# Chosen rows of an expert layer: stationary gate weights from a GpSimd ring, and a mask on the transposed gate product

## The chip, the cores and the metric

The kernel runs on one core of a Trainium2 chip. The metric is the time of one execution on the device in microseconds. Engines are named as in the profile: PE is TensorE's matmul, PEld its weight load, DVE is VectorE, ACT is ScalarE, POOL is GpSimd, SP is the engine that issues most transfers.

## The reference

Two blocks of a model work on 2 x 1024 rows of 128 numbers. The second block ends in a mixture of 160 experts with 64 hidden units each; every row has 8 chosen experts. What matters here is:

```python
h1 = jax.nn.silu(jnp.einsum('th,eih->eti', x, w_gate))
h1w = h1 * combine.T[:, :, None]
routed = jnp.einsum('eti,ehi->th', h1w, w_down)
```

`combine` is the weight of a chosen expert and zero elsewhere.

## The kernel before

The 160 experts stand in W as 80 pairs (NP), so that one 128x128 tile holds the gate weights of two experts with 64 hidden units each, and another their down weights. Of the 16 row tiles, 6 are computed "dense": every pair of experts on all of their rows, in 160 steps of 384 columns. A step is gate (L1847), silu (ScalarE, L752), weighting (VectorE, L1295) and down (L1853). G1 = 60 of the steps come ahead of the stage of the chosen rows, the other 100 behind it.

The other 10 row tiles (NS) are computed by chosen rows. Their rows are scattered by GpSimd (L519) into a table in memory, sorted by pair of experts, in 160 slot tiles of 128 rows (NTL); within a tile the rows of the first expert of the pair come first, then those of the second. Four tiles make a batch (QB), 40 batches in all (NBT). pair_at holds for each slot tile the column in W of its pair; TensorE's queue loads four of these numbers into registers (load_pairs, L1878) and uses them as addresses (L1875). MK holds two masks for each slot tile: which rows belong to the first expert and which to the second.

A batch b passes, in this order: a transfer into XSB (L396, ring of 4); four transposes on TensorE (inputs_T, L1885) and ScalarE's eviction into xsT (L540); the gate product (slot_gate, L1894) with the rows as the stationary operand and a part of W at a register's address as the moving one, so that rows come out on partitions and hidden units on columns, in bank 2; silu into SIb (slot_silu, L773); the mask (slot_mask, L1351), one operation on 512 columns into HMb; four transposes (hidden_T, L1903) into bank 3 and their eviction into hTb (L1359); the down product (slot_down, L1912) with the hidden rows as the stationary operand; ScalarE's eviction into Yb (outputs), and the store. VectorE has besides two slot weights (slot_weight, L1363) in each round: operations on two SBUF tiles of 160 columns with an accumulated result. GpSimd has nothing to do in the stage; at its end it gathers the results (L531).

Each engine's order is written out by hand. TensorE's round k is: inputs_T(k), slot_gate(k-1), hidden_T(k-2), slot_down(k-3). ScalarE's is inputs_T(k), slot_silu(k-1), outputs(k-3). The first batches are laced into the last dense steps ahead of the stage (g = G1-4 on), and the first gates of the next dense steps into the last rounds.

Of the kernel before, what the change touches and what calls it, by code (L numbers as in the profile page):

```python
# [13 lines left out]
P = 128  # L14


def two_block_layer_kernel(
# [60 lines left out]
    with es:  # L78
        def sb(name, shape, dt, stack=es):
            return stack.enter_context(nc.sbuf_tensor(name, shape, dt))  # L80
# [41 lines left out]
        slots = sb("slots", [P, NTL + 1], F32)  # L122
        ones = sb("ones", [P, P], F32)
        spare_i = sb("spare_i", [P, NS * TOPK], I32)
        spare = sb("spare", [P, NS, TOPK], F32)
# [6 lines left out]
        zeros = sb("zeros", [P, 512], F32, ph0)  # L132
        rank_tmp = sb("rank_tmp", [P, P], F32, ph0)
        ss = sb("ss", [P, NG, GT * 32], F32, ph0)
        rt = sb("rt", [P, NG, GT * 32], F32, ph0)
# [54 lines left out]
        MT = sb("MT", [P, DC * DW], F32, ph1)  # L190
        MK = sb("MK", [P, NTL, 2], F32, ph1)
        hTb = sb("hTb", [P, 2, QB * P], F32, ph1)
# [22 lines left out]
        wk = sb("wk", [P, NS, TOPK], F32, ph1)  # L215
        junk = sb("junk", [P, 4, NE], F32, ph1)
        ph1.close()
# [4 lines left out]
        def mid(n):  # L222
# [19 lines left out]
        xsT = HT[:, 0:T // 2].rearrange("p (s n) -> p s n", s=2)  # L242
        SIb = HT[:, T // 2:T].rearrange("p (s n) -> p s n", s=2)
        HMb = XT[:, T - 2 * QB * P:T].rearrange("p (s n) -> p s n", s=2)
        Yb = w_raw[:, :, :, :, :].rearrange("p s a b n -> p s (a b n)")
# [14 lines left out]
            "res_dve g_pe s_act m_dve d_pe "  # L260
            "xsl0 xsl1 xsl2 xsl3 tx_pe tx_act gx_pe sb_act hm_dve th_pe th_dve dn_pe y_act yst0 yst1 yst2 yst3 y_zero "
            "wk_dve yg0 yg1 yg2 yg3 yg4 yg5 add_dve mt_act mt_dve fo_pe fo_dve stored"
# [194 lines left out]
        def _(pool):  # L457
# [21 lines left out]
            for g in range(NG):  # L479
                pool.wait_ge(S["r1_dve"], g // CB + 1)  # L480
                for t in range(GT * g, GT * g + GT):
# [7 lines left out]
            nc.gpsimd.iota(slot_i[:, :], pattern=[[P, NTL + 1]], base=0, channel_multiplier=1)  # L489
            nc.gpsimd.iota(spare_i[:, :], pattern=[[-P, NS * TOPK]], base=0, channel_multiplier=0)  # L490
            pool.drain()
            nc.gpsimd.tensor_copy(spare[:, :, :].rearrange("p t k -> p (t k)"), spare_i[:, :])
            nc.gpsimd.affine_select(out=rank_tmp[:, :], in_=rank_tmp[:, :], compare_op=ALU.is_gt, fill=0.0,
                                    base=0, pattern=[[1, P]], channel_multiplier=-1)
# [3 lines left out]
                                    base=0, pattern=[[-1, P]], channel_multiplier=1)  # L498
            pool.drain()
            nc.gpsimd.tensor_copy(rank_own[:, :], rank_tmp[:, :]).then_inc(S["rank_pool"], 1)  # L500
            pool.wait_ge(S["qkv_act"], NT)
# [13 lines left out]
            for t in range(NS):  # L515
                if t % NRS == 0:
                    pool.wait_ge(S["rows_dve"], t // NRS + 1)
                for k in range(TOPK):
                    pool.indirect_dma_start(  # L519
                        out=xs_dram, out_offset=bass.IndirectOffsetOnAxis(ap=rows_i[:, t, k:k + 1], axis=0),  # L520
                        in_=XN[:, TS0 + t, :], in_offset=None).then_inc(S["scattered"], 16)

            pool.wait_ge(S["y_zero"], 16)
# [14 lines left out]
        def _(act):  # L538
# [230 lines left out]
            def slot_silu(b):  # L769
                act.wait_ge(S["gx_pe"], b + 1)  # L770
                if b >= 2:
                    act.wait_ge(S["hm_dve"], b - 1)
                nc.scalar.activation(SIb[:, b % 2, :], bank(2), ACT.Silu).then_inc(S["sb_act"], 1)  # L773

# [5 lines left out]

            for k in range(NBT + 3):
                if k < NBT:
                    inputs_T(k)
                if 1 <= k < NBT + 1:
                    slot_silu(k - 1)
                if k > NBT:
                    silu(G1 + k - NBT - 1)
                if k >= 3:
                    outputs(k - 3)

            for g in range(G1 + 2, G2):
                silu(g)
# [5 lines left out]
        def _(dve):  # L798
# [518 lines left out]
            def tile_masks():  # L1317
                dve.wait_ge(S["tab_pe"], 1)
                nc.vector.tensor_copy(pair_at[:, :], bank(7)[:, 0:NTL])
                odd = bank(7)[:, NTL:2 * NTL]  # L1320
                TT(MK[:, :, 0], slots[:, 0:NTL], odd, ALU.is_lt)
                TT(MK[:, :, 1], slots[:, 0:NTL], odd, ALU.is_ge).then_inc(S["tab_dve"], 1)

            def residual(g):
# [3 lines left out]
                if g == 2 * NG - 1:  # L1328
                    last.then_inc(S["res_dve"], 1)

            for g in range(AHEAD - 1):
                weigh(g)
            for g in range(G1):
                if g + AHEAD - 1 < G1:
                    weigh(g + AHEAD - 1)
                for n in weights_at(g):
                    if n % 2 == 1:
                        weights(n)
                if g == 2:
                    tile_table()  # L1340
                if g == TABLE_G:
                    tile_masks()
                if 12 <= g < 12 + 2 * NG:
                    residual(g - 12)

            def slot_mask(b):
                dve.wait_ge(S["sb_act"], b + 1)
                if b >= 2:
                    dve.wait_ge(S["th_pe"], b - 1)
                shape = "p (j e i) -> p j e i"  # L1350
                TT(HMb[:, b % 2, :].rearrange(shape, j=QB, e=2), SIb[:, b % 2, :].rearrange(shape, j=QB, e=2),  # L1351
                   MK[:, QB * b:QB * b + QB, :].unsqueeze(3).broadcast_to([P, QB, 2, INTER]), ALU.mult)\
                    .then_inc(S["hm_dve"], 1)

            def hidden_T(b):
                dve.wait_ge(S["th_pe"], b + 1)
                if b >= 2:
                    dve.wait_ge(S["dn_pe"], b - 1)
                nc.vector.tensor_copy(hTb[:, b % 2, :], bank(3)).then_inc(S["th_dve"], 1)  # L1359

            def slot_weight(n):
                t, k = n // TOPK, n % TOPK
                STT(junk[:, n % 4, :], KEY[:, t, :], sel[:, t, k:k + 1], PRS[:, t, :], ALU.is_equal, ALU.mult,  # L1363
                    accum_out=wk[:, t, k:k + 1])

# [12 lines left out]

            for k in range(NBT + 3):
                if 1 <= k < NBT + 1:  # L1380
                    slot_mask(k - 1)
                if 2 <= k < NBT + 2:
                    hidden_T(k - 2)
                if k < NBT:
                    for n in range(2 * k, 2 * k + 2):
                        slot_weight(n)
                if k == NBT + 1:
                    weigh(G1)
                    dve.drain()
                    scale_weights()  # L1390
# [31 lines left out]
        def _(pe):  # L1422
# [465 lines left out]
            def slot_gate(b):  # L1888
                pe.wait_ge(S["tx_act"], b + 1)
                if b >= 1:  # L1890
                    pe.wait_ge(S["sb_act"], b)
                at = pairs(b)
                for j in range(QB):
                    last = MM(bank(2)[:, P * j:P * j + P], xsT[:, b % 2, P * j:P * j + P], Wf[:, bass.ds(at[j], P)],  # L1894
                              start=True, stop=True)
                last.then_inc(S["gx_pe"], 1)

            def hidden_T(b):
                pe.wait_ge(S["hm_dve"], b + 1)
                if b >= 1:  # L1900
                    pe.wait_ge(S["th_dve"], b)
                for j in range(QB):
                    last = TR(bank(3)[:, P * j:P * j + P], HMb[:, b % 2, P * j:P * j + P], ident[:, :])  # L1903
                last.then_inc(S["th_pe"], 1)

            def slot_down(b):
                pe.wait_ge(S["th_dve"], b + 1)
                if b >= 2:
                    pe.wait_ge(S["y_act"], b - 1)
                at = pairs(b)  # L1910
                for j in range(QB):
                    last = MM(bank(4 + b % 2)[:, P * j:P * j + P], hTb[:, b % 2, P * j:P * j + P], Wd[:, bass.ds(at[j], P)],  # L1912
                              start=True, stop=True)
                last.then_inc(S["dn_pe"], 1)
# [21 lines left out]

            for k in range(2, NBT + 3):
                if k < NBT:
# [4 lines left out]
                if k > NBT:  # L1943
                    pe.wait_ge(S["tx_act"], NBT)
                    gate(G1 + k - NBT - 1)
                if k < NBT + 2:
                    hidden_T(k - 2)
                if k >= 3:
                    slot_down(k - 3)

            pe.wait_ge(S["sb_act"], NBT)
            gate(G1 + 2)
            pe.wait_ge(S["th_dve"], NBT)
            gate(G1 + 3)
# [44 lines left out]
```

## Time and profile before

| | |
|---|---|
| median of 3 runs | 727.5 us (727.19 to 730.13) |
| the profiled execution | 727.82 us, its span 726.1 us |
| busy over the span: PE, PEld, DVE, ACT, POOL | 676.7, 392.7, 470.0, 468.8, 185.9 us |
| stage of the chosen rows, first gate to first down behind it | 484.19 to 594.67 us |

Times in the rows are microseconds from the start of the span unless marked ns. Busy time says how long an engine worked, not whether anything waited for it; which wait ends last in a stage is read from the waits and the timeline. A matmul's length in the timeline covers its way through the pipeline, so the distance between starts is what counts.

### The profile page before, as it was taken

How to read it: one execution, taken by the hardware profiler on the slowest of the kernel's cores; microseconds unless marked ns; L12 is line 12 of the kernel's file. 1: busy time of each engine (PE TensorE's matmuls, PEld its weight loads, DVE VectorE, ACT ScalarE, POOL GpSimd, SP SyncE). 2: the span in 40 equal slices, each digit the busy share in tenths (PEclk: the TensorE clock that was granted, in tenths of full speed). 3: DMA queues.
4: the chain of work that ended last, by engine and by line, in shares of the span. 5: the costliest groups of instructions: out<-in, count | busy, mean ns of one | idle time of the engine just before them, and what ended most of it. 6: DMA issues, size and time to landing. Idle time of an engine off the chain costs nothing.

```text
span 726.1 us, 12889 instructions
## 1 busy us (share of the span) xinstructions
PE 676.7 (93%) x4252; PEld 392.7 (54%) x4252; DVE 470.0 (65%) x1255; ACT 468.8 (65%) x665; POOL 185.9 (26%) x209
## 2 busy tenths in 40 slices
PE   5868899999999999799888999999999999999998
PEld 3512222222222222698665666679999985555554
DVE  7778957543846688467535664557777765666764
ACT  4869989899999999477632444446666653333332
POOL 1730000000000000000077777500000007777740
PEclk9969999999999999999999999999999999999999
DMA  8999900000000000001046999976667538888873
GB/s 246 378 308 282 352 31 2 0 1 2 1 1 1 1 1 1 1 1 59 1 137 201 281 265 293 283 223 187 195 192 200 186 129 211 204 203 202 205 195 103
DMA packets 81720, 104.69 MB, mean 144 GB/s; under 512 B 28982, under 2 KB 45654, under 8 KB 81654
## 3 DMA queue, kind: packets, MB, share of 16 engines
q1 hardware_dynamic: 76534, 93.36, 44.0%
q0 software_dynamic: 5120, 10.50, 6.4%
q8 instruction: 36, 0.59, 0.3%
q14 instruction: 30, 0.25, 0.1%
HBM read 70.83 MB, written 43.48 MB: 157 GB/s over the span
## 4 chain that ended last, share of the span: by engine, by line
PE 74%; DVE 13%; ACT 7%; issue 4%; DVEq 1%; POOL 0%; POOLq 0%; ACTq 0%
PE PS L1853 14%; PE PS L1847 14%; PE PS L1496 8%; ACT E L593 6%; PE PS L1894 5%; PE PS L1912 5%; PE PS L1482 3%; PE PS L1885 3%; PE PS L1903 2%; PE PS L1774 2%; PE PS L1545 2%; PE PS L1633 2%; PE PS L1448 2%; PE PS L1623 1%; PE PS L1759 1%
## 5 line engine op out<-in xcount | busy, mean ns | idle before, releaser
L593 ACT ACTIVATE E<-PS 128x1536 f32<-128x1536 f32 x171 | 233.9, 1522 | 16.9 <-PE PS L1482 16.4
L752 ACT ACTIVATE SI<-PS 128x384 f32<-128x384 f32 x160 | 78.4, 490 | 129.1 <-PE PS L1847 118.4
L1496 PE MATMUL PS<-E,VS 128*32 128x512 f32 x1024 | 138.0, 620 | 2.5 <-ACT E L593 1.3
L1295 DVE TENSOR_TENSOR HM<-SI,CWB 128x384 f32<-128x384 f32 x160 | 88.6, 556 | 77.1 <-ACT SI L752 76.4
L1853 PE MATMUL PS<-HM,W 128*128 128x384 f32 x320 | 129.8, 489 | 2.5 <-DVE HM L1295 2.5
L1847 PE MATMUL PS<-XT,W 128*128 128x384 f32 x320 | 129.6, 489 | 0.0
L519 POOL DMA_INDIRECT expert_inputs<-XN,rows_i x80 | 80.5, 1006 | 57.6 <-issue 57.6
L1853 PEld LDWEIGHTS PS<-HM,W 128*128 128x128 f32 x320 | 61.0, 192 | 44.8 <-issue 3.7
L1482 PEld LDWEIGHTS PS<-QT,KT 32*128 32x128 f16 x512 | 16.5, 91 | 114.0 <-ACT E L593 95.3
L1482 PE MATMUL PS<-QT,KT 32*128 32x512 f16 x512 | 67.0, 390 | 11.6 <-ACT E L593 10.1
L1847 PEld LDWEIGHTS PS<-XT,W 128*128 128x128 f32 x320 | 58.1, 191 | 32.5 <-ACT SI L752 0.3
L531 POOL DMA_INDIRECT XN<-expert_outputs,rows_i x32 | 31.2, 975 | 140.7 <-DMA expert_outputs<-w_raw 131.3
L470 POOL COPY VS<-V 128x256 f32<-128x256 f32 x8 | 4.3, 543 | 208.2 <-PE PS L1496 190.2
L1351 DVE TENSOR_TENSOR XT<-HT,MK 128x512 f32<-128x512 f32 x40 | 27.7, 692 | 32.3 <-ACT HT L773 32.3
L540 ACT ACTIVATE w_raw<-PS 128x512 f32<-128x512 f32 x40 | 23.9, 597 | 29.6 <-PE PS L1912 29.6
L1894 PE MATMUL PS<-W,HT 128*128 x320 | 42.5, 276 | 0.1
L1496 PEld LDWEIGHTS PS<-E,VS 128*32 128x32 f32 x1024 | 21.8, 110 | 38.0 <-issue 36.5
L1912 PE MATMUL PS<-W,hTb 128*128 x320 | 42.3, 275 | 0.0
L1894 PEld LDWEIGHTS PS<-W,HT 128*128 128x128 f32 x320 | 39.0, 192 | 0.7 <-issue 0.3
L1912 PEld LDWEIGHTS PS<-W,hTb 128*128 128x128 f32 x320 | 39.0, 192 | 0.3
L540 ACT ACTIVATE W<-PS 128x512 f32<-128x512 f32 (+2 forms) x41 | 22.3, 563 | 20.1 <-PE PS L1774 14.5
L531 POOL DMA_INDIRECT Hn<-expert_outputs,rows_i x32 | 31.5, 985 | 9.8 <-issue 9.8
(293 smaller groups left out, 1000.2 us busy)
## 6 DMA issues: line engine op xcount, KB each, us to landing
CWB<-combine_weights SPq DMA_DIRECT2D x160, 192.0 KB, 4.2
expert_inputs<-zeros SPq DMA_DIRECT2D x8, 1280.0 KB, 14.3
w_raw<-expert_weights SPq DMA_DIRECT2D x40, 256.0 KB, 5.9
Hn<-expert_inputs SPq DMA_DIRECT2D x40, 256.0 KB, 3.1
expert_outputs<-w_raw SPq DMA_DIRECT2D x40, 256.0 KB, 3.2
expert_weights<-in_L_ffn_w_gate_dram SPq DMA_DIRECT2D x4, 1280.0 KB, 9.2
expert_weights<-in_L_ffn_w_down_dram SPq DMA_DIRECT2D x8, 640.0 KB, 8.4
expert_outputs<-zeros SPq DMA_DIRECT2D x1, 5120.0 KB, 17.6
```

The costliest lines, as they stand in the source:

```text
L519: pool.indirect_dma_start(out=xs_dram, out_offset=bass.IndirectOffsetOnAxis(ap=rows_i[:, t, k:k + 1], axis=0), in_=XN[:, TS0 + t, :], in_o ...
L531: pool.indirect_dma_start(out=YG[t % YSLOTS][:, k, :], out_offset=None, in_=y_dram, in_offset=bass.IndirectOffsetOnAxis(ap=rows_i[:, t, k: ...
L540: return nc.scalar.activation(dst, src, ACT.Copy)
L593: nc.scalar.activation(E[:, g % RING, 0:w, :], PS[:, 3 * (g % 2):3 * (g % 2) + w, :], ACT.Exp, scale=SCALE0).then_inc(S["exp_act"], 1)
L752: nc.scalar.activation(SI[:, g % 2, :], gate_bank(g)[:, 0:DW], ACT.Silu).then_inc(S["s_act"], 1)
L1295: TT(HM[:, g % 4, :], SI[:, g % 2, :], CWB[:, w % 4, DW * c:DW * c + DW], ALU.mult)\
L1482: last = MM(bank(3 * (g % 2) + u % 3), KT[r, n, P * k:P * k + P], QT[r, n, CH * c:CH * c + CH], start=True, stop=True)
L1496: last = MM(PS[32 * c:32 * c + 32, 6, :], VS[:, s, k, c, :], E[:, u // 3 % RING, u % 3, :], start=(k == 0), stop=(k == NB - 1), skip_group ...
L1847: MM(gate_bank(g)[:, 0:DW], W[:, w, 0, :], XT[:, DW * c:DW * c + DW], start=True, stop=True)\
L1853: MM(bank(c)[:, 0:DW], W[:, w, 1, :], HM[:, g % 4, :], start=(w == 0), stop=(w == NP - 1), skip_group_check=True).then_inc(S["d_pe"], 1)
L1894: last = MM(bank(2)[:, P * j:P * j + P], xsT[:, b % 2, P * j:P * j + P], Wf[:, bass.ds(at[j], P)], start=True, stop=True)
L1912: last = MM(bank(4 + b % 2)[:, P * j:P * j + P], hTb[:, b % 2, P * j:P * j + P], Wd[:, bass.ds(at[j], P)], start=True, stop=True)
```

## The change

The gate product swaps its operands. GpSimd copies the gate weights of a batch's four tiles out of W, at addresses from registers, into a ring of two slots (WGb, in the place of HMb). TensorE takes these as the stationary operand and xsT as the moving one, so that the product comes out with hidden units on partitions and rows on columns, in banks 2 and 3 in turn. ScalarE's silu writes back into the same bank. The mask is now by column, with another limit for each half of the partitions: a comparison of the column's number (at_slot, its sign turned in the lower half by half_sign) with one number per partition and slot tile (even_to), which is one scalar_tensor_tensor for each slot tile, four for each batch. It writes hTb directly. hidden_T is gone from TensorE and VectorE, and each engine's loop has one round less. Half of the slot weights, 40 of 80, move into the last 40 dense steps ahead of the stage, and one stands in each round.

```diff
@@ GpSimd, setup
+            nc.gpsimd.iota(at_i[:, :], pattern=[[1, P]], base=0, channel_multiplier=0)
+            nc.gpsimd.memset(half_sign[:, :], 1.0)
+            nc.gpsimd.memset(half_sign[INTER:P, :], -1.0)
+            nc.gpsimd.tensor_copy(at_slot[:, :], at_i[:, :])
+            nc.gpsimd.tensor_scalar(at_slot[:, :], at_slot[:, :], 0.5, half_sign[:, 0:1], ALU.add, ALU.mult)
@@ GpSimd, after the scatters
+            regs = [pool.alloc_register(f"stage{i}") for i in range(2 * QB)]
+            pool.wait_ge(S["tab_dve"], 1)
+            pool.wait_ge(S["wev_act"], evicted_by(NGRP - 2)[1])
+            pool.wait_ge(S["wev_dve"], evicted_by(NGRP - 1)[1])
+            for b in range(NBT):
+                mine = regs[QB * (b % 2):QB * (b % 2) + QB]
+                pool.load(mine, pair_at[0:1, QB * b:QB * b + QB])
+                if b >= 2:
+                    pool.wait_ge(S["gx_pe"], b - 1)
+                for j in range(QB):
+                    at = pool.snap(mine[j], min_val=0, max_val=2 * P * (NP - 1))
+                    last = nc.gpsimd.tensor_copy(WGb[:, b % 2, P * j:P * j + P], Wf[:, bass.ds(at, P)])
+                last.then_inc(S["wg_pool"], 1)
@@ ScalarE, slot_silu(b)
-                if b >= 2:
-                    act.wait_ge(S["hm_dve"], b - 1)
-                nc.scalar.activation(SIb[:, b % 2, :], bank(2), ACT.Silu).then_inc(S["sb_act"], 1)
+                nc.scalar.activation(bank(2 + b % 2), bank(2 + b % 2), ACT.Silu).then_inc(S["sb_act"], 1)
@@ VectorE, tile_masks
-                TT(MK[:, :, 0], slots[:, 0:NTL], odd, ALU.is_lt)
-                TT(MK[:, :, 1], slots[:, 0:NTL], odd, ALU.is_ge).then_inc(S["tab_dve"], 1)
+                TT(even_to[:, :], bank(7)[:, NTL:2 * NTL], slots[:, 0:NTL], ALU.subtract)
+                dve.drain()
+                TS(even_to[:, :], even_to[:, :], slots[:, 0:1], half_sign[:, 0:1], ALU.add, ALU.mult)\
+                    .then_inc(S["tab_dve"], 1)
@@ VectorE, the dense steps ahead of the stage
+                if g >= G1 - NBT:
+                    slot_weight(g - G1 + NBT)
@@ VectorE, slot_mask(b)
                 if b >= 2:
-                    dve.wait_ge(S["th_pe"], b - 1)
-                TT(HMb[:, b % 2, :].rearrange(shape, j=QB, e=2), SIb[:, b % 2, :].rearrange(shape, j=QB, e=2),
-                   MK[:, QB * b:QB * b + QB, :].unsqueeze(3).broadcast_to([P, QB, 2, INTER]), ALU.mult)\
-                    .then_inc(S["hm_dve"], 1)
-
-            def hidden_T(b):
-                dve.wait_ge(S["th_pe"], b + 1)
-                if b >= 2:
                     dve.wait_ge(S["dn_pe"], b - 1)
-                nc.vector.tensor_copy(hTb[:, b % 2, :], bank(3)).then_inc(S["th_dve"], 1)
+                for j in range(QB):
+                    n = QB * b + j
+                    last = STT(hTb[:, b % 2, P * j:P * j + P], at_slot[:, :], even_to[:, n:n + 1],
+                               bank(2 + b % 2)[:, P * j:P * j + P], ALU.is_lt, ALU.mult)
+                last.then_inc(S["hm_dve"], 1)
@@ VectorE, a round
-            for k in range(NBT + 3):
+            for k in range(NBT + 2):
                 if 1 <= k < NBT + 1:
                     slot_mask(k - 1)
-                if 2 <= k < NBT + 2:
-                    hidden_T(k - 2)
                 if k < NBT:
-                    for n in range(2 * k, 2 * k + 2):
-                        slot_weight(n)
+                    slot_weight(NBT + k)
@@ TensorE, slot_gate(b)
-                if b >= 1:
-                    pe.wait_ge(S["sb_act"], b)
-                at = pairs(b)
+                if b >= 2:
+                    pe.wait_ge(S["hm_dve"], b - 1)
+                pe.wait_ge(S["wg_pool"], b + 1)
                 for j in range(QB):
-                    last = MM(bank(2)[:, P * j:P * j + P], xsT[:, b % 2, P * j:P * j + P], Wf[:, bass.ds(at[j], P)],
+                    last = MM(bank(2 + b % 2)[:, P * j:P * j + P], WGb[:, b % 2, P * j:P * j + P], xsT[:, b % 2, P * j:P * j + P],
                               start=True, stop=True)
@@ TensorE, a round: hidden_T is gone, slot_down moves up by one batch
-            for k in range(2, NBT + 3):
+            for k in range(2, NBT + 2):
...
-                if k < NBT + 2:
-                    hidden_T(k - 2)
-                if k >= 3:
-                    slot_down(k - 3)
+                slot_down(k - 2)
```

ScalarE's loop is shortened in the same way, with outputs(k-2) in the place of outputs(k-3).

## Rows read from the trace of the kernel before

**Rows 1.** The page: busy us (share of span) xinstructions; a group

```profile
PE 676.7 (93%) x4252; PEld 392.7 (54%) x4252; DVE 470.0 (65%) x1255; ACT 468.8 (65%) x665; POOL 185.9 (26%) x209
...
L752 ACT ACTIVATE SI<-PS 128x384 f32<-128x384 f32 x160 | 78.4, 490 | 129.1 <-PE PS L1847 118.4
```

**Rows 2.** Windows view, the middle of the stage: us, busy by engine, clock, DMA

```profile
500.00:580.00 80.00, 79.99 (x718) 79.47 (x717) 56.45 (x180) 50.33 (x90) 0.00 (x0) 1.00 0.68 196
```

**Rows 3.** Waits from 491 to 587: who for whom, total us, times, longest

```profile
DVE XT L1351 <- ACT HT L773: 27.8, 36, 1.0
...
PEld PS L1885 <- issue: 0.2, 1, 0.2
```

**Rows 4.** Timeline of one round: start us, length us, engine, line, operation

```profile
539.68 0.97 PEld L1894 LDWEIGHTS PS<-W,HT 128*128 128x128 f32 x8
...
540.06 0.37 DVE L1363 SCALAR_TENSOR_TENSOR junk<-KEY,sel,PRS 128x160 f32<-128x160 f32 x1
...
540.36 0.38 DVE L1363 SCALAR_TENSOR_TENSOR junk<-KEY,sel,PRS 128x160 f32<-128x160 f32 x1
540.57 0.47 PEld L1903 LDWEIGHTS PS<-ident,XT 128*128 128x128 f32 x4
...
540.88 0.60 ACT L773 ACTIVATE HT<-PS 128x512 f32<-128x512 f32 x1 [0.24 <-PE PS L1894]
541.01 0.97 PEld L1912 LDWEIGHTS PS<-W,hTb 128*128 128x128 f32 x8
...
541.51 0.69 DVE L1351 TENSOR_TENSOR XT<-HT,MK 128x512 f32<-128x512 f32 x1 [0.76 <-ACT HT L773]
541.90 0.47 PEld L1885 LDWEIGHTS PS<-ident,Hn 128*128 128x128 f32 x4
...
542.34 0.64 PEld L1894 LDWEIGHTS PS<-W,HT 128*128 128x128 f32 x5
```

**Rows 5.** Timeline at the stage's start and end

```profile
478.67 0.69 DVE L1285 COPY W<-PS 128x512 f32<-128x512 f32 x1
...
484.19 1.18 PEld L1894 LDWEIGHTS PS<-W,HT 128*128 128x128 f32 x8
...
486.54 0.97 PEld L1894 LDWEIGHTS PS<-W,HT 128*128 128x128 f32 x8
...
587.53 0.97 PEld L1894 LDWEIGHTS PS<-W,HT 128*128 128x128 f32 x8
...
594.67 0.51 PEld L1853 LDWEIGHTS PS<-HM,W 128*128 128x128 f32 x2
```

**Rows 6.** VectorE on 128 columns, by line: ns min/median/max, starts, form

```profile
L1399 DVE SCALAR_TENSOR_TENSOR X<-XN,wk,X x32: 350/352/353, 611.8 to 688.5; 128x128 f32<-128x128 f32 x32
L1138 DVE TENSOR_TENSOR X<-X,PS x16: 279/286/289, 301.5 to 327.6; 128x128 f32<-128x128 f32 x16
L821 DVE TENSOR_TENSOR rw<-rn x4: 291/292/307, 20.9 to 71.5; 128x128 f32<-128x128 f32 x4
```

**Rows 7.** GpSimd's copy and its arithmetic, by line: ns min/median/max

```profile
L470 POOL COPY VS<-V x8: 400/401/1386, 22.1 to 235.6; 128x256 f32<-128x256 f32 x8
L482 POOL TENSOR_SCALAR XN<-X,mv,ir x16: 785/794/1377, 24.1 to 37.2; 128x128 f32<-128x128 f32 x16
```

**Rows 8.** Register operations in TensorE's queue, by line: ns min/median/max

```profile
L1878 PEldq TENSOR_LOAD <-pair_at x40: 329/418/839, 478.7 to 584.1; - x40
L1875 PEldq FUSED_REGOPS  x80: 150/159/168, 483.7 to 592.2; - x80
L1912 PEldq FUSED_REGOPS  x120: 46/51/51, 490.1 to 592.7; - x120
```

**Rows 9.** GpSimd's scatters by line: ns min/median/max, first and last start

```profile
L519 POOL DMA_INDIRECT expert_inputs<-XN,rows_i x80: 954/958/1452, 362.4 to 465.9; - x80
```

**Rows 10.** Timeline of GpSimd and VectorE from 22 to 24 us

```profile
22.05 1.82 POOL L470 COPY VS<-V 128x256 f32<-128x256 f32 x2 [17.95 <-ACT V L540]
22.35 1.26 DVE L895 TENSOR_TENSOR QK<-QK,rn 128x1024 f32<-128x1024 f32 x1
```

More of the change, by code:

```diff
@@ L123, in two_block_layer_kernel @@
         ones = sb("ones", [P, P], F32)
+        at_slot = sb("at_slot", [P, P], F32)
+        half_sign = sb("half_sign", [P, 1], F32)
         spare_i = sb("spare_i", [P, NS * TOPK], I32)
@@ L133, in two_block_layer_kernel @@
         rank_tmp = sb("rank_tmp", [P, P], F32, ph0)
+        at_i = sb("at_i", [P, P], I32, ph0)
         ss = sb("ss", [P, NG, GT * 32], F32, ph0)
@@ L190, in two_block_layer_kernel @@
         MT = sb("MT", [P, DC * DW], F32, ph1)
-        MK = sb("MK", [P, NTL, 2], F32, ph1)
+        even_to = sb("even_to", [P, NTL], F32, ph1)
         hTb = sb("hTb", [P, 2, QB * P], F32, ph1)
@@ L215, in two_block_layer_kernel @@
         wk = sb("wk", [P, NS, TOPK], F32, ph1)
-        junk = sb("junk", [P, 4, NE], F32, ph1)
+        junk = sb("junk", [P, 8, NE], F32, ph1)
         ph1.close()
@@ L242, in two_block_layer_kernel @@
         xsT = HT[:, 0:T // 2].rearrange("p (s n) -> p s n", s=2)
-        SIb = HT[:, T // 2:T].rearrange("p (s n) -> p s n", s=2)
-        HMb = XT[:, T - 2 * QB * P:T].rearrange("p (s n) -> p s n", s=2)
+        WGb = XT[:, T - 2 * QB * P:T].rearrange("p (s n) -> p s n", s=2)
         Yb = w_raw[:, :, :, :, :].rearrange("p s a b n -> p s (a b n)")
@@ L260, in two_block_layer_kernel @@
             "res_dve g_pe s_act m_dve d_pe "
-            "xsl0 xsl1 xsl2 xsl3 tx_pe tx_act gx_pe sb_act hm_dve th_pe th_dve dn_pe y_act yst0 yst1 yst2 yst3 y_zero "
+            "xsl0 xsl1 xsl2 xsl3 wg_pool tx_pe tx_act gx_pe sb_act hm_dve dn_pe y_act yst0 yst1 yst2 yst3 y_zero "
             "wk_dve yg0 yg1 yg2 yg3 yg4 yg5 add_dve mt_act mt_dve fo_pe fo_dve stored"
@@ L490, in _ @@
             nc.gpsimd.iota(spare_i[:, :], pattern=[[-P, NS * TOPK]], base=0, channel_multiplier=0)
+            nc.gpsimd.iota(at_i[:, :], pattern=[[1, P]], base=0, channel_multiplier=0)
+            nc.gpsimd.memset(half_sign[:, :], 1.0)
+            pool.drain()
+            nc.gpsimd.memset(half_sign[INTER:P, :], -1.0)
             pool.drain()
             nc.gpsimd.tensor_copy(spare[:, :, :].rearrange("p t k -> p (t k)"), spare_i[:, :])
+            nc.gpsimd.tensor_copy(at_slot[:, :], at_i[:, :])
             nc.gpsimd.affine_select(out=rank_tmp[:, :], in_=rank_tmp[:, :], compare_op=ALU.is_gt, fill=0.0,
@@ L787, in _ @@
                     silu(G1 + k - NBT - 1)
-                if k >= 3:
-                    outputs(k - 3)
-            for g in range(G1 + 2, G2):
+                if k >= 2:
+                    outputs(k - 2)
+            for g in range(G1 + 1, G2):
                 silu(g)
@@ L1319, in tile_masks @@
                 nc.vector.tensor_copy(pair_at[:, :], bank(7)[:, 0:NTL])
-                odd = bank(7)[:, NTL:2 * NTL]
-                TT(MK[:, :, 0], slots[:, 0:NTL], odd, ALU.is_lt)
-                TT(MK[:, :, 1], slots[:, 0:NTL], odd, ALU.is_ge).then_inc(S["tab_dve"], 1)
+                TT(even_to[:, :], bank(7)[:, NTL:2 * NTL], slots[:, 0:NTL], ALU.subtract)
+                dve.drain()
+                TS(even_to[:, :], even_to[:, :], slots[:, 0:1], half_sign[:, 0:1], ALU.add, ALU.mult)\
+                    .then_inc(S["tab_dve"], 1)
             def residual(g):
@@ L1329, in residual, with slot_weight @@
                     last.then_inc(S["res_dve"], 1)
+            def slot_weight(n):
+                t, k = n // TOPK, n % TOPK
+                STT(junk[:, n % 8, :], KEY[:, t, :], sel[:, t, k:k + 1], PRS[:, t, :], ALU.is_equal, ALU.mult,
+                    accum_out=wk[:, t, k:k + 1])
             for g in range(AHEAD - 1):
@@ L1348, in slot_mask @@
                 if b >= 2:
-                    dve.wait_ge(S["th_pe"], b - 1)
-                shape = "p (j e i) -> p j e i"
-                TT(HMb[:, b % 2, :].rearrange(shape, j=QB, e=2), SIb[:, b % 2, :].rearrange(shape, j=QB, e=2),
-                   MK[:, QB * b:QB * b + QB, :].unsqueeze(3).broadcast_to([P, QB, 2, INTER]), ALU.mult)\
-                    .then_inc(S["hm_dve"], 1)
-            def hidden_T(b):
-                dve.wait_ge(S["th_pe"], b + 1)
-                if b >= 2:
-                    dve.wait_ge(S["dn_pe"], b - 1)
-                nc.vector.tensor_copy(hTb[:, b % 2, :], bank(3)).then_inc(S["th_dve"], 1)
[L1361 to L1364, printed above, removed]
+                    dve.wait_ge(S["dn_pe"], b - 1)
+                for j in range(QB):
[3 more added lines that the diff above has]
+                last.then_inc(S["hm_dve"], 1)
             def scale_weights():
@@ L1377, in scale_weights @@
                 dve.drain()
-            for k in range(NBT + 3):
+            for k in range(NBT + 2):
                 if 1 <= k < NBT + 1:
                     slot_mask(k - 1)
-                if 2 <= k < NBT + 2:
-                    hidden_T(k - 2)
                 if k < NBT:
-                    for n in range(2 * k, 2 * k + 2):
-                        slot_weight(n)
+                    slot_weight(NBT + k)
                 if k == NBT + 1:
@@ L1889, in slot_gate, with slot_down @@
                 pe.wait_ge(S["tx_act"], b + 1)
-                if b >= 1:
-                    pe.wait_ge(S["sb_act"], b)
-                at = pairs(b)
+                if b >= 2:
+                    pe.wait_ge(S["hm_dve"], b - 1)
+                pe.wait_ge(S["wg_pool"], b + 1)
                 for j in range(QB):
-                    last = MM(bank(2)[:, P * j:P * j + P], xsT[:, b % 2, P * j:P * j + P], Wf[:, bass.ds(at[j], P)],
+                    last = MM(bank(2 + b % 2)[:, P * j:P * j + P], WGb[:, b % 2, P * j:P * j + P], xsT[:, b % 2, P * j:P * j + P],
                               start=True, stop=True)
                 last.then_inc(S["gx_pe"], 1)
-            def hidden_T(b):
+            def slot_down(b):
                 pe.wait_ge(S["hm_dve"], b + 1)
[L1900 to L1907, printed above, removed]
                 if b >= 2:
@@ L1945, in _ @@
                     gate(G1 + k - NBT - 1)
-                if k < NBT + 2:
-                    hidden_T(k - 2)
-                if k >= 3:
-                    slot_down(k - 3)
-            pe.wait_ge(S["sb_act"], NBT)
+                slot_down(k - 2)
+            gate(G1 + 1)
+            pe.wait_ge(S["hm_dve"], NBT)
             gate(G1 + 2)
-            pe.wait_ge(S["th_dve"], NBT)
             gate(G1 + 3)
```

## The prediction

> **What bounds the kernel now.** I read the page first. TensorE is busy for 93% of the span and GpSimd for 26% [rows 1], but such shares are averages, so the stage of the chosen rows is read by itself. The view by windows shows what it is: over 80 us in the middle of it TensorE is busy for 79.99 us, VectorE for 56.45, ScalarE for 50.33, and GpSimd for nothing at all, at a granted clock of 1.00, the 2.4 GHz level [rows 2]. The view of waits agrees: VectorE waits for the silu in each of some 36 rounds, 27.8 us in all, and TensorE's weight loads wait 0.2 us in all [rows 3]. So TensorE's own work sets this stage, and the timeline of one round shows its parts, by weight loads [rows 4]: gate 539.68 to 540.57 (0.89 us), transposes of the hidden rows to 541.01 (0.44), down to 541.90 (0.89), transposes of the next inputs to 542.34 (0.44). Sum 2.66 us a round, for 40 batches. From the first gate to the first weight load of down after the stage it is 484.19 to 594.67 [rows 5], 110.5 us.
>
> **Removed.** The four transposes, 0.44 us of TensorE a round, and VectorE's eviction of them and its one masking operation on 512 columns. If TensorE stayed the bound, the round would be 2.22 us. Whether it stays the bound is the question, since a batch's mask now stands directly between its gate and its down product.
>
> **ScalarE.** It keeps three operations of 0.60 us on 512 columns [rows 4]: 1.8 of 2.22 us, no bound. The silu now writes PSUM, which no row shows for this engine. Bounds are 0.49, its silu of 384 columns [rows 1], and 0.69, VectorE's operation on the same 512 [rows 4]; I take 0.60, the same operation into SBUF.
>
> **VectorE.** A batch now takes four scalar_tensor_tensor of 128 columns with a per-partition scalar, one input in PSUM. The same operation from SBUF takes 0.35 us [rows 6]. PSUM as a source costs nothing that shows: a two-input operation of 128 columns takes 286 ns with PSUM and 292 without [rows 6]. Back to back they overlap: on 160 columns the operation lasts 0.37 and the next starts 0.30 after it [rows 4], so 0.07 less than its length; for 128 columns 0.28. Masks: 3 x 0.28 + 0.35 = 1.19 us. With one slot weight (0.37) that is 1.6 us a round: no bound by itself. The other 40 slot weights move to the 40 steps before the stage, each 0.37 us in a step of one dense gate and one down, 1.3 us by the tail below, in which VectorE has gaps and TensorE is the bound: nothing.
> The Trainium skill would have the masks dearer: "VectorE: DVE Perf Modes", section "The TRN2 errata", gives 120 cycles of fixed cost from PSUM against 58 from SBUF, an estimate of 0.26 us more for four masks and so a round 0.13 longer. The pair of rows just named disagrees, and I go by it.
>
> **GpSimd.** New work in the stage: per batch one load of four registers and four copies of 128x128 with an address from a register. The nearest row, a copy of 256 columns, takes 0.40 us undisturbed [rows 7]. If all of that went by the column, 128 would take 0.20; if none, 0.40. The bound above is 0.79, GpSimd's two-step arithmetic on 128 columns [rows 7]. I take 0.30, the middle of the copy's two readings, as it is the same operation. TensorE's queue pays 0.42 us (0.33 to 0.84) for the load of four registers and 0.16 for the first register operation behind a wait [rows 8]. GpSimd: 0.42 + 0.16 + 4 x 0.30 = 1.8 us a round, under 2.22. The ring has two slots: a batch's copies may start when the gate two batches earlier is done, some 1.2 us after that began, and are wanted two rounds after its beginning, which leaves 3.5 us for 1.4 of work; so latency is covered, and only the sum counts. At the start its queue is past the 80 scatters, the last issued at 465.9 [rows 9], and waits for the last weights, 478.67 + 0.69 [rows 5]; five copies and loads later is still ahead of the first gate at 484.19. The setup operations added to it, some 3 us in all, come ahead of the copies that it makes once in some 30 us up to 235.6 [rows 7], and nothing in this block needs them earlier.
>
> **The path that now sets the round.** Measured from a gate's first weight load: silu starts 1.20 later (539.68 to 540.88) and lasts 0.60 [rows 4], VectorE starts 0.03 behind it, masks 1.19: 3.02. Then TensorE's queue, which waits there, must run a register operation (0.16), so down loads at about 3.25. TensorE would have been there at 2.22 + 0.89 = 3.11: it idles 0.14. Behind the wait stands also the load of registers for a later batch, which until now ran under work queued ahead. From the wait on: register operations for four products, some 0.65 (one of 0.16 and three of 0.05 [rows 8], and the issue of eight loads and eight matmuls between them; an estimate from these), 0.42 for the load, 0.1 for the next wait: the input transposes are issued 1.17 after the mask, against 0.23 + 0.89 = 1.12 by the matmuls. With an extra 0.05 for the long loads (up to 0.84), 1.22. Then 0.44 until the gate of the second batch after. As one gate stands between, two rounds take 3.02 + 1.22 + 0.44 = 4.68, a round 2.34 us.
>
> **The sum.** The first two gates stay where they are, 484.19 and 486.54 [rows 5]. Then 38 rounds of 2.34, less 0.44 for the last, which has no inputs to transpose: last gate at 575.0, against 587.53 [rows 5]. The old tail, 594.67 - 587.53 = 7.14, holds one gate, two times four transposes, three downs and four dense gates: 7.14 - 0.89 - 0.88 - 2.67 leaves 0.67 for each of the last. The new one is 3.25 to the last batch's down, 0.89 for it and three dense gates: 6.15. Down of the next stage starts at 581.15 instead of 594.67: 13.5 us earlier. Everything behind, the stores, the gathers and the 100 steps that TensorE bounds, moves along. The profiled execution took 727.8 us with a span of 726.1, so it becomes 714.3; the median of the runs is 0.3 lower, so 714.0.
>
> **The rivals.**
> - TensorE stays the bound (0.12): masks overlap more, or silu into PSUM is quicker, and the register loads hide. 2.22 a round, with small gaps 2.24: another 38 x 0.10 less, 710. For it: only 0.14 is missing. Against it: the queue can no longer run ahead.
> - GpSimd becomes the bound, but under the old round (0.26). It needs 0.58 + 4c, so from c = 0.44 a copy it exceeds 2.34. Ways there: register addresses that don't overlap the copies (0.1 each), and its read of SBUF held up by VectorE's slot weight, which reads two SBUF tiles. The rows show such a hold: of two copies of 0.40 issued together at 22.05, the pair took 1.82 while VectorE's multiplication of two SBUF tiles ran from 22.35 to 23.61 [rows 10]. One slot weight of 0.37 a round gives 1.8 + 0.4 = 2.2, and with 0.1 of addressing on each copy 2.6: 38 x 0.26 more, 724; with either alone the round stays at 2.34 and the case is the first. The Trainium skill has this rule, in "SBUF — State Buffer", section "Who interferes with whom": an operation of VectorE with two SBUF inputs locks GpSimd's reads out for its whole length. By that rule, the masks, which read one tile of SBUF, would not hold the copies up.
> - Slower (0.15): the copy costs over 0.53 us, where the round reaches 2.69 and the 1.0 us won in the tail is used up too. With arithmetic's 0.79 as its price the round is 3.74 and the kernel ends 38 x 1.4 = 53 us later than in the first case, near 767; just beyond the point it is 730. Against it: the 0.40 for double the columns.
> - The change does nothing (0.02): the transposes' time goes into the mask's wait in full; two rounds of 2.66 need masks of 1.83 us in all, 0.46 each, where the row has 0.28 to 0.35: 727.
> The likeliest case, the path through the mask, has 0.45, and its own range is 711.5 to 717.5 (masks 0.05 dearer or cheaper each, silu 0.1 either way).
>
> **How the numbers follow.** A difference under 0.5%, 3.6 us, is about what a measurement of this kernel can't tell from none. The range goes from TensorE's bound, 709.5, to the middle of GpSimd's case, 722.5, and leaves out its upper end and the slower case. Faster by over 0.5% (under 723.9): 0.45 + 0.12 + most of 0.26, 0.79. Within: 0.06. Slower: 0.15.
>
> **What would show it.** In the timeline of a round: gates 2.34 apart on average; 4 masks of 0.35, spaced 0.28, ending 1.8 after the silu's start; down's weight load waiting on VectorE for 0.1 to 0.2; GpSimd's copies at 0.30 and done well ahead of their gate. GpSimd's waits named ahead of the gate, a round over 2.4, or masks over 0.33 apart would prove a step wrong. The forecast is wrong as a whole if a copy with a register address costs over 0.44.

## The result and the profile after

The changed kernel takes 717.0 us (median of 4 runs, 715.0 to 717.9) against 727.35 for the kernel before (4 runs, 725.5 to 730.1): a ratio of 0.985, with a 95% interval of 0.981 to 0.989. That is 10.3 us less in the medians, a gain of 1.5%: small, but the whole interval lies under 1. 714.0 was forecast, with 709.5 to 722.5 as the range. Run again beside the kernel before, it had 715.6 and a ratio of 0.984 (0.981 to 0.986). The profiled execution took 715.0 us with a span of 713.1, 13.0 shorter than the span of before.

The page of the changed kernel, its first row and groups of the stage (as [rows 1], and line, operation, names, shapes, count | busy us, mean ns | idle before):

```profile
PE 662.3 (93%) x4092; PEld 379.5 (53%) x4092; DVE 462.1 (65%) x1335; ACT 469.2 (66%) x665; POOL 226.7 (32%) x374
...
L1380 DVE SCALAR_TENSOR_TENSOR hTb<-at_slot,even_to,PS 128x128 f32<-128x128 f32 x160 | 44.9, 343 | 37.2 <-ACT PS L793 37.2
L542 POOL COPY XT<-W 128x128 f32 x160 | 40.9, 299 | 68.6 <-PE PS L1909 52.5
L1919 PE MATMUL PS<-W,hTb 128*128 x320 | 43.7, 280 | 0.3 <-DVE hTb L1380 0.3
L1909 PE MATMUL PS<-HT,XT 128*128 128x128 f32 x320 | 42.3, 275 | 0.0
```

The windows view of the stage, answering to [rows 2]. TensorE is no longer busy without a break: 58.45 of 60 us. GpSimd, idle before, works for 25.55.

```profile
500.00:560.00 60.00, 58.45 (x508) 57.23 (x507) 36.08 (x152) 42.69 (x77) 25.55 (x103) 1.00 0.77 223
```

The waits from 491 to 575, answering to [rows 3]. GpSimd waits for the gate that frees a slot, and is not late. TensorE's waits bear the name of no engine but "issue": its own queue has nothing ready, ahead of the input transposes (L1900).

```profile
POOL XT L542 <- PE PS L1909: 47.5, 35, 1.9
DVE hTb L1380 <- ACT PS L793: 33.8, 36, 1.5
...
PEld PS L1900 <- issue: 3.1, 9, 0.6
...
PE PS L1900 <- issue: 1.3, 4, 0.4
```

The timeline of two rounds, answering to [rows 4]; gate is L1909, down L1919:

```profile
531.25 0.97 PEld L1909 LDWEIGHTS PS<-HT,XT 128*128 128x128 f32 x8
...
532.14 1.00 PEld L1919 LDWEIGHTS PS<-W,hTb 128*128 128x128 f32 x8
...
532.45 0.58 ACT L793 ACTIVATE PS<-PS 128x512 f32<-128x512 f32 x1 [0.24 <-PE PS L1909]
532.58 1.00 POOL L542 COPY XT<-W 128x128 f32 x4 [1.30 <-PE PS L1909]
533.06 1.12 DVE L1380 SCALAR_TENSOR_TENSOR hTb<-at_slot,even_to,PS 128x128 f32<-128x128 f32 x4 [0.87 <-ACT PS L793]
...
533.44 0.42 PEld L1900 LDWEIGHTS PS<-ident,Hn 128*128 128x128 f32 x4 [0.29 <-issue]
...
533.83 0.97 PEld L1909 LDWEIGHTS PS<-HT,XT 128*128 128x128 f32 x8
...
536.05 0.97 PEld L1909 LDWEIGHTS PS<-HT,XT 128*128 128x128 f32 x8
```

Silu begins 1.20 us after the gate's first load (531.25 to 532.45) and the masks end at 534.18, 2.93 after it. One round here is 2.58 us, with the queue's gap ahead of the transposes, the next 2.22. Of the 38 distances between gates from the second gate on, fifteen are 2.22 to 2.23, twelve 2.29 to 2.35, ten between 2.44 and 2.91, and the last, which has no inputs to transpose, is 1.79. Nine of the ten long ones hold a register load of TensorE's queue of 0.60 to 0.86 us: a load of 0.64 makes its round 2.55, one of 0.71 makes it 2.67 and one of 0.86 makes it 2.91, where most rounds with a load of 0.33 are 2.22 and 2.30 in turn.

The stage's start and end, answering to [rows 5]:

```profile
484.52 1.18 PEld L1909 LDWEIGHTS PS<-HT,XT 128*128 128x128 f32 x8
...
486.70 0.97 PEld L1909 LDWEIGHTS PS<-HT,XT 128*128 128x128 f32 x8
...
575.96 0.97 PEld L1909 LDWEIGHTS PS<-HT,XT 128*128 128x128 f32 x8
...
581.77 0.51 PEld L1868 LDWEIGHTS PS<-HM,W 128*128 128x128 f32 x2
```

From the first gate to the first down behind the stage it is 97.25 us, against 110.5. The 38 rounds take 575.96 - 486.70 = 89.26, 2.349 each, and the tail 5.81. So the stage is 13.2 us shorter and the span 13.0: the gain lies in the stage. The stage begins between 482.7 and 485.6 in the profiles here, although all but the kernel before and f_weights_back have the same work ahead of it, so up to 3 us are spread between executions.

The register operations of the two queues, by line (ns min/median/max), answering to [rows 8]; L1893 is TensorE's load of registers, L537 the new one of GpSimd:

```profile
L1893 PEldq TENSOR_LOAD <-pair_at x40: 328/338/862, 479.0 to 573.1; - x40
L537 POOLq TENSOR_LOAD <-pair_at x40: 316/768/888, 480.0 to 571.1; - x40
```

### The profile page after: what moved, and what is told of

It is laid out like the page before. It is cut to its first block, busy times and chain, and to the rows that moved or that the text cites. A ratio compares the mean times of both kernels' runs of the same rounds, so it can differ in the third digit from the quotient of the medians.

```text
span 713.1 us, 12740 instructions
## 1 busy us (share of the span) xinstructions
PE 662.3 (93%) x4092; PEld 379.5 (53%) x4092; DVE 462.1 (65%) x1335; ACT 469.2 (66%) x665; POOL 226.7 (32%) x374
## 4 chain that ended last, share of the span: by engine, by line
PE 72%; DVE 14%; ACT 8%; issue 4%; DVEq 2%; POOL 0%; POOLq 0%; ACTq 0%
PE PS L1868 15%; PE PS L1862 14%; PE PS L1511 7%; ACT E L615 6%; PE PS L1919 5%; PE PS L1909 5%; PE PS L1497 3%; PE PS L1900 3%; PE PS L1789 3%; PE PS L1648 2%; PE PS L1560 2%; PE PS L1463 2%; PE PS L1638 1%; PE PS L1774 1%; DVE qy L884 1%
## 5 line engine op out<-in xcount | busy, mean ns | idle before, releaser
L1511 PE MATMUL PS<-E,VS 128*32 128x512 f32 x1024 | 135.8, 610 | 2.5 <-ACT E L615 1.3
L1380 DVE SCALAR_TENSOR_TENSOR hTb<-at_slot,even_to,PS 128x128 f32<-128x128 f32 x160 | 44.9, 343 | 37.2 <-ACT PS L793 37.2
L542 POOL COPY XT<-W 128x128 f32 x160 | 40.9, 299 | 68.6 <-PE PS L1909 52.5
L1919 PE MATMUL PS<-W,hTb 128*128 x320 | 43.7, 280 | 0.3 <-DVE hTb L1380 0.3
L1909 PE MATMUL PS<-HT,XT 128*128 128x128 f32 x320 | 42.3, 275 | 0.0
L1919 PEld LDWEIGHTS PS<-W,hTb 128*128 128x128 f32 x320 | 38.8, 191 | 1.3 <-issue 1.3
L1909 PEld LDWEIGHTS PS<-HT,XT 128*128 128x128 f32 x320 | 39.0, 192 | 0.3
```

The costliest lines, as they stand in the source:

```text
L1380: last = STT(hTb[:, b % 2, P * j:P * j + P], at_slot[:, :], even_to[:, n:n + 1], bank(2 + b % 2)[:, P * j:P * j + P], ALU.is_lt, ALU.mult)
L1511: last = MM(PS[32 * c:32 * c + 32, 6, :], VS[:, s, k, c, :], E[:, u // 3 % RING, u % 3, :], start=(k == 0), stop=(k == NB - 1), skip_group ...
L1909: last = MM(bank(2 + b % 2)[:, P * j:P * j + P], WGb[:, b % 2, P * j:P * j + P], xsT[:, b % 2, P * j:P * j + P], start=True, stop=True)
```

## The experiments

Two theories were held against each other. M is the recorded one: the path gate, silu, mask, down sets the pace of two rounds, and the register load of TensorE's queue, which has no lead while it waits there, comes on top. Q says that the mask has slack and only the register loads cost. The ratio given is to the kernel before in the same set of runs, with its 95% interval; the round is the mean of the 38, read from the distances of the gates' first weight loads in the timeline.

**after_again**, the changed kernel unaltered.

> The changed kernel once more, unaltered, as the reference of the other kernels here. 714 to 718 us, rounds of 2.22 and 2.30 us with some of 2.5 to 2.9, mean 2.35.

715.6 us, ratio 0.984 (0.981 to 0.986); round 2.326. Eight of the 40 register loads of TensorE's queue are over 0.5 us here, against twelve in the first profile.

**a_no_load**, TensorE's register loads left out from batch 4 on, so that later batches are multiplied with the down weights of the first four.

```diff
-                    load_pairs(k)
+                    if k < 4:
+                        load_pairs(k)
                     inputs_T(k)
```

> Leaves out the register loads of TensorE's queue from batch 4 on (later batches use the down weights of the first four). Theory Q (the round is TensorE's 2.22 us plus what its queue loses at the load of registers): all rounds fall to 2.22, the long ones of 2.5 to 2.9 vanish, 38 x 0.13 = 4.9 us less than the changed kernel. Theory M (the path through the mask sets the round, as predicted, 2.34 on average): two rounds are the measured 2.93 to the masks' end, 0.22, 0.89 and 0.44, 2.24 each; the average falls too, but a short wait of down behind the mask remains in each round.

713.2 us, ratio 0.979 (0.976 to 0.982); round 2.262. The long rounds are gone, but not the alternation: 2.22 and 2.30 in turn nearly all through, and none over 2.35 after the stage's first two. The weight loads in the timeline show what is left:

```profile
531.07 0.97 PEld L1909 LDWEIGHTS PS<-HT,XT 128*128 128x128 f32 x8
532.04 0.97 PEld L1919 LDWEIGHTS PS<-W,hTb 128*128 128x128 f32 x8
532.93 0.47 PEld L1900 LDWEIGHTS PS<-ident,Hn 128*128 128x128 f32 x4
533.37 0.97 PEld L1909 LDWEIGHTS PS<-HT,XT 128*128 128x128 f32 x8
534.27 0.86 PEld L1919 LDWEIGHTS PS<-W,hTb 128*128 128x128 f32 x7
```

and the masks of the batch whose gate began at 528.85, 2.22 ahead of the first of these:

```profile
530.66 1.12 DVE L1380 SCALAR_TENSOR_TENSOR hTb<-at_slot,even_to,PS 128x128 f32<-128x128 f32 x4 [0.91 <-ACT PS L793]
```

In one round down follows the gate's start by 0.97 us, in the next by 0.90, its own pace. Two rounds take 4.52. The path gives the same: the masks' end 2.93 behind the gate (528.85 to 531.78), down's first load 0.26 behind that (532.04), then 0.89 and 0.44. Theory Q's 2.22 in all rounds did not come.

**b_one_mask**, one operation on 512 columns for a batch's four masks, all with the limit of the first tile.

```diff
-                for j in range(QB):
-                    n = QB * b + j
-                    last = STT(hTb[:, b % 2, P * j:P * j + P], at_slot[:, :], even_to[:, n:n + 1],
-                               bank(2 + b % 2)[:, P * j:P * j + P], ALU.is_lt, ALU.mult)
+                tiles = "p (j i) -> p j i"
+                last = STT(hTb[:, b % 2, :].rearrange(tiles, j=QB), at_slot[:, :].unsqueeze(1).broadcast_to([P, QB, P]),
+                           even_to[:, QB * b:QB * b + 1], bank(2 + b % 2).rearrange(tiles, j=QB), ALU.is_lt, ALU.mult)
```

> One masking operation of 512 columns for each batch in place of four of 128; the limit of the batch's first tile is used for all four. The mask ends 0.43 us sooner (0.69 in place of 1.12). Theory M: two rounds get 0.43 shorter, down to TensorE's bound, 2.22: about 4.5 us less. Theory Q: the average round stays at 2.35 and the time at that of the changed kernel within 1 us, since the loads of registers cost the same.

710.2 us, ratio 0.976 (0.974 to 0.979); every round 2.22 to 2.23 but the last (1.78), so 2.212 in the mean. The operation takes 0.75, so the mask ends 0.37 sooner, and TensorE is busy for all of the 60 us:

```profile
500.00:560.00 60.00, 60.00 (x543) 60.00 (x542) 28.36 (x83) 44.92 (x82) 27.23 (x108) 1.00 0.85 237
```

The register loads were all still there and cost nothing, but nearly all were short in this run, so that it does not show by itself that long ones are covered:

```profile
L1892 PEldq TENSOR_LOAD <-pair_at x40: 327/333/603, 478.4 to 567.2; - x40
```

It shows that the mask had no slack, against Q. Of its few long loads, those of 0.60 and 0.58 stood in rounds of 2.22, where loads of 0.60 to 0.64 made rounds of 2.44 to 2.58 in the changed kernel. That a queue which has not had to wait covers long loads is shown by the kernel before, where twelve loads of 0.59 to 0.75 stand in the stage, eleven of them in rounds of 2.66 to 2.68 and one in a round of 2.74; the four of 0.80 to 0.84 made rounds of 2.77 to 2.85. One of the eleven, with the gates on either side:

```profile
545.00 0.97 PEld L1894 LDWEIGHTS PS<-W,HT 128*128 128x128 f32 x8
...
L1878 PEldq TENSOR_LOAD <-pair_at x1: 729/729/729, 546.4 to 546.4; - x1
...
547.66 0.97 PEld L1894 LDWEIGHTS PS<-W,HT 128*128 128x128 f32 x8
```

So long loads cost what they do while the mask's wait takes the queue's lead.

**b_mask6**, two more masking operations for a batch, ahead of the four.

```diff
+                for x in range(2):
+                    to = T // 2 + P * ((2 * b + x) % 8)
+                    STT(HT[:, to:to + P], at_slot[:, :], even_to[:, QB * b + x:QB * b + x + 1],
+                        bank(2 + b % 2)[:, P * x:P * x + P], ALU.is_lt, ALU.mult)
                 for j in range(QB):
```

> Two masking operations more for each batch, into a tile that nothing reads, ahead of the four. The mask ends 0.52 us later. Theory M: two rounds take 4.52 + 0.52 and the long loads, 2.6 on average, 38 x 0.26 = 10 us over the changed kernel. Theory Q: the mask has slack in the average round of 2.35, at most 2 to 5 us.

725.25 us, ratio 0.996 (0.994 to 0.998); round 2.637, alternating 3.05 to 3.22 and 2.22 but for the last four. Against 2.326 and 2.349 that is 0.29 to 0.31 a round for 0.52 more of mask: the half, 0.26, as a path does that spans two rounds, and a little more, for which the register loads, over 0.5 us in nearly every other round here, are the likely reason. Now the wait of the matmuls for down has VectorE's name, while that of the weight loads is still "issue":

```profile
PEld PS L1923 <- issue: 7.2, 14, 0.5
PE PS L1923 <- DVE hTb L1384: 4.6, 14, 0.3
```

**d_load8**, eight registers every second round.

```diff
-            def load_pairs(b):
-                pe.load(regs[QB * (b % 4):QB * (b % 4) + QB], pair_at[0:1, QB * b:QB * b + QB])
+            def load_pairs(b, n=1):
+                pe.load(regs[QB * (b % 4):QB * (b % 4) + QB * n], pair_at[0:1, QB * b:QB * b + QB * n])
...
-                    load_pairs(k)
+                    if k % 2 == 0:
+                        load_pairs(k, 2)
                     inputs_T(k)
```

> TensorE's queue loads eight registers every second round in place of four in each. Theory Q: if a load of eight costs as much as one of four, half of the losses vanish, 2 to 2.5 us less; if it costs twice as much, nothing is gained or up to 2 us lost. Theory M: 0.5 us at most either way.

723.6 us, ratio 0.994 (0.992 to 0.996), 8 us slower than the changed kernel, outside what either theory allowed. By line, a load of eight takes over three times the median of a load of four:

```profile
L1893 PEldq TENSOR_LOAD <-pair_at x21: 340/1141/1563, 477.2 to 578.6; - x21
```

With a load of 1.12 to 1.27 us a round takes 3.04 to 3.24, and the one between them 2.22. By these rounds and those of the changed kernel, what a load has beyond some 0.3 to 0.4 us goes into its round (an estimate); so one of 1.14 costs about 0.8, where two of 0.33 cost nothing. What neither theory had is that eight registers take so much longer than two times four.

**c_copies8**, eight copies a batch on GpSimd in place of four.

```diff
                 for j in range(QB):
                     at = pool.snap(mine[j], min_val=0, max_val=2 * P * (NP - 1))
+                    if j < 4:
+                        to = T // 2 + P * ((4 * b + j) % 8)
+                        nc.gpsimd.tensor_copy(HT[:, to:to + P], Wf[:, bass.ds(at, P)])
                     last = nc.gpsimd.tensor_copy(WGb[:, b % 2, P * j:P * j + P], Wf[:, bass.ds(at, P)])
```

> Eight copies for each batch on GpSimd, the added four into columns that nothing reads. GpSimd's sum a round is 0.65 for its register load, 0.15, and 4 x 0.25 = 1.0 now; with eight it is 2.8 and becomes the bound: rounds of 2.8, 17 us over the changed kernel. If the copies overlapped the register load, 2.2 and no change.

716.4 us, ratio 0.984 (0.981 to 0.988); round 2.346, no change. The timeline of GpSimd, with VectorE's slot weight:

```profile
530.98 0.30 POOL L544 COPY HT<-W 128x128 f32 x1 [0.36 <-PE PS L1912]
531.21 0.30 POOL L545 COPY XT<-W 128x128 f32 x1
531.45 0.30 POOL L544 COPY HT<-W 128x128 f32 x1
531.46 1.12 DVE L1383 SCALAR_TENSOR_TENSOR hTb<-at_slot,even_to,PS 128x128 f32<-128x128 f32 x4 [0.99 <-ACT PS L796]
...
532.50 0.38 DVE L1357 SCALAR_TENSOR_TENSOR junk<-KEY,sel,PRS 128x160 f32<-128x160 f32 x1
532.63 0.40 POOL L545 COPY XT<-W 128x128 f32 x1
...
533.20 0.30 POOL L544 COPY HT<-W 128x128 f32 x1 [0.17 <-PE PS L1912]
```

Copies follow each other 0.24 apart, so eight take 1.9 to 2.05 us, and the next batch's begin 0.17 to 0.36 behind the last, although the register load takes 0.69 in the median here: it runs under the copies still in GpSimd's queue. The sum with the load on its own was wrong, and with four copies GpSimd has over half of its time to spare. The copy that meets the slot weight takes 0.40 and not 0.30; those beside the masks keep their pace. With "SBUF — State Buffer", section "Who interferes with whom", in the Trainium skill, this agrees: two SBUF inputs hold GpSimd's reads up, one does not. The size of the hold is 0.10 here, beside a slot weight of 0.38.

**f_weights_back**, all 80 slot weights in the stage again, two a round.

```diff
-                if g >= G1 - NBT:
-                    slot_weight(g - G1 + NBT)
...
-                    slot_weight(NBT + k)
+                    for n in range(2 * k, 2 * k + 2):
+                        slot_weight(n)
```

> The 40 slot weights that were moved ahead of the stage stand in it again, two a round. Both theories: no change, within 1 us, as VectorE's sum is 1.9 us of 2.35 and the weights come after the mask; copies of GpSimd that meet one are held up to 0.37 us, which the ring covers. If the hold of GpSimd mattered, rounds would be longer by 0.1 or more, 4 us.

715.6 us, ratio 0.983 (0.979 to 0.987); round 2.353. No change: that part of the edit is worth nothing either way, and the hold of GpSimd is covered.

**g_down_halves**, the mask signals after two tiles and again after four, and down waits for each half.

```diff
@@ VectorE, slot_mask(b)
-                last.then_inc(S["hm_dve"], 1)
+                    if j % 2 == 1:
+                        last.then_inc(S["hm_dve"], 1)
@@ TensorE, slot_gate(b)
-                    pe.wait_ge(S["hm_dve"], b - 1)
+                    pe.wait_ge(S["hm_dve"], 2 * (b - 1))
@@ TensorE, slot_down(b)
-                pe.wait_ge(S["hm_dve"], b + 1)
+                pe.wait_ge(S["hm_dve"], 2 * b + 1)
...
                 for j in range(QB):
+                    if j == 2:
+                        pe.wait_ge(S["hm_dve"], 2 * b + 2)
```

> The changed kernel in full, but the mask signals after its second and its fourth operation, and the down product waits for each half by itself. Theory M (the path gate, silu, mask, down sets two rounds at 4.52, and long register loads come on top since the waiting queue has no lead): the first half is ready 0.52 sooner, so two rounds could be 4.0, TensorE is the bound again at 2.22 to 2.25 a round, and long loads are mostly covered; 4 to 5 us less than the changed kernel. Theory Q (only the loads cost): the average stays at 2.33 to 2.35 or grows by the added wait.

709.9 us (5 runs, 708.7 to 710.0), ratio 0.975 (0.973 to 0.978), with everything computed: the best full kernel, 18.6 us below the one before. Every round is 2.22 to 2.23 but the last, and TensorE is busy throughout:

```profile
500.00:560.00 60.00, 60.00 (x543) 60.00 (x541) 38.50 (x163) 44.99 (x82) 27.04 (x108) 1.00 0.83 235
```

The register loads are short here too, 38 of 40 under 0.36, so it is not shown how long ones would do in this kernel:

```profile
L1894 PEldq TENSOR_LOAD <-pair_at x40: 328/332/550, 478.4 to 567.1; - x40
```

**h_load_moved**, TensorE's register load between the gate and down's wait.

```diff
-                    load_pairs(k)
                     inputs_T(k)
                 if k < NBT + 1:
                     slot_gate(k - 1)
+                if k < NBT:
+                    load_pairs(k)
```

> The changed kernel in full, with TensorE's register load moved from ahead of the input transposes to between the gate product and the down product's wait for the mask. If the long loads (0.6 to 0.9 us) come from where in the round they begin, next to the transfers that SP issues, they become short (0.33) here, and they run in the time in which the queue waits for the mask anyway: rounds of 2.22 and 2.30 as without loads, 2.26 to 2.28 on average, 2.5 to 3.5 us less than the changed kernel. If their length is chance, 8 to 12 of 40 stay long and each delays the down product: the average stays at 2.33 or more.

712.3 us, ratio 0.979 (0.976 to 0.981); round 2.255, 2.22 and 2.30 in turn, as without loads. The gain came, but the reason given for it fell: the loads did not become short, 31 of 40 became long.

```profile
L1893 PEldq TENSOR_LOAD <-pair_at x40: 330/766/907, 479.8 to 570.8; - x40
```

They now stand where the queue waits for the mask in any case, which hides even 0.77 us. That their length depends on when in the round they run is shown; what makes them long was not separated. Loads in GpSimd's queue at the same time can't be the whole reason, as in the kernel before, where GpSimd has none, 17 of 40 are over 0.5 us.

## Why the prediction held, and where its terms were off

- **The bound of before, and what is removed.** Right: with the mask's path shortened, the round is TensorE's 2.22 (b_one_mask, g_down_halves).
- **ScalarE.** Silu into PSUM takes 0.58 us, 0.60 was taken.
- **VectorE.** A mask takes 0.34, spaced 0.26, in all 1.12; 1.19 was taken from 0.35 and 0.28. PSUM as a source costs nothing that shows: 343 ns against 352 from SBUF [rows 6]. The page "VectorE: DVE Perf Modes" of the Trainium skill, section "The TRN2 errata", would have made the four 0.26 dearer, an estimate from its table; the measurement decides against it here. The moved slot weights cost nothing (f_weights_back).
- **GpSimd.** The copy is 0.29 to 0.30, as taken. Its register load was under-sized (0.77 in the median, not 0.42) and wrongly added to the copies, which it overlaps; spaced 0.24, they need 1.0 us a round and not 1.8. The rival in which GpSimd becomes the bound was therefore much weaker than 0.26, and so was the slower one (c_copies8).
- **The path through the mask.** Right as a mechanism: without the loads two rounds take what the path adds up to (a_no_load), a shorter mask brings TensorE's bound back (b_one_mask), and of a longer one about half passes to each round (b_mask6). Its sum is right by two errors that cancel. Without the loads two rounds take 4.52, where the sum without its allowance for loads had 3.02 + 1.12 + 0.44 = 4.58: the masks end at 2.93 and not 3.02, and down follows 0.26 behind and not 0.23; and the loads add 0.13 to 0.18 in two rounds, where it had 0.10. Together 4.65 to 4.70, against 4.68. The share of the loads was the under-sized term. The forecast that down would idle 0.14 in every round, and in VectorE's name, missed: where the loads are short, the pace is 2.22 and 2.30 in turn and down is late by 0.07 in every other round, and what the long loads cost stands ahead of the input transposes under "issue".
- **Tail.** 5.81 us, 6.15 was taken. Most of the difference is in the dense gates: from the end of the last batch's down (580.04) to the first dense down it is 1.73, where three gates of 0.67 were taken.
- **The sum.** A stage 13.5 us shorter was forecast, 13.2 measured. The median came out 3.0 above the forecast in the first set of runs and 1.6 in the second. Between profiles the length of the loads and the start of the stage are seen to vary, by up to 1 and 3 us; which execution the medians follow can't be read from one profile each, and that part stays open.

## What to carry to other kernels

When a step is taken out of a chain that runs on several engines, write down the path from the first engine back to itself with the number of rounds it spans, not only each engine's sum: here every engine had room in 2.35 us, and the path still held. Where a path is nearly as long as the bound, also count what the waiting queue has to do behind the wait, since it can't do it ahead any more. A signal for half of the data is the cheap repair: two increments in place of one brought 709.9 us (ratio 0.975) where the change alone brought 715.6 to 717.0 (0.984 to 0.985).

## What the hardware showed that was not expected

- A load of four registers from SBUF takes 0.33 us in most cases and 0.6 to 0.9 in others, and how often it is long depends on its place in the round: 0.34 in the median ahead of the input transposes, 0.77 behind the gate. The place in the queue does not decide alone: ahead of the transposes 17 of 40 are over 0.5 us in the kernel before, 12 and 8 in the two profiles of the changed one, and 4 and 2 in b_one_mask and g_down_halves. A load of eight takes 1.14 in the median, over three times as long as the 0.34 of a load of four at that place.
- GpSimd's register load runs under its copies. Copies of 128x128 of 0.30 us each start 0.24 apart, each with an address from a register, so reading the address leaves no gap between them.
- A wait on one engine shows up in the trace on another instruction: most of what was lost behind the mask's wait stood as idle time with the releaser "issue" ahead of the transposes (3.1 us of the weight loads in nine waits), and not as a wait of down for VectorE (0.3 us in all).
